# A decoder layer on one core: the unmasked attention's scores as four 64x64 tiles of the array instead of two of 128x64

**Profiler page.** One profiled execution on the slowest core, in us unless ns is written; L12 is line 12 of the kernel. 1 busy time (PEld: TensorE's weight loads), 2 busy tenths in 40 slices (PEclk: granted clock), 3 DMA queues, 4 the chain that ended last, 5 costly groups with the idle time before them and its releaser, 6 DMA issues.

```text
span 573.3 us, 14237 instructions
## 1 busy us (share of the span) xinstructions
PE 454.9 (79%) x5348; PEld 286.1 (50%) x5348; DVE 388.3 (68%) x1093; ACT 247.9 (43%) x430; POOL 112.1 (20%) x116
## 2 busy tenths in 40 slices
PE   2376449948999699969996999969996999697683
PEld 1134214624656556645664666645565556553452
DVE  6827414765757894779667876789578955782685
ACT  2151125325562456425643555444643565144261
POOL 9201120240011302140024001221204011300001
PEclk9998759996999899979999899989998999798998
DMA  6633223321143213421242124221432002200001
GB/s 218 188 114 115 83 75 105 117 79 54 60 129 94 74 57 120 126 68 36 85 142 73 41 85 129 80 73 56 129 110 73 2 22 75 74 0 22 1 0 38
DMA packets 45065, 46.20 MB, mean 81 GB/s; under 512 B 6368, under 2 KB 40288, under 8 KB 44896
## 3 DMA queue, kind: packets, MB, share of 16 engines
q1 hardware_dynamic: 45024, 45.64, 25.5%
HBM read 34.87 MB, written 10.49 MB: 79 GB/s over the span
## 4 chain that ended last, share of the span: by engine, by line
PE 58%; DVE 20%; issue 6%; ACT 6%; DMA 4%; POOL 3%; SPq 2%; DVEq 0%; POOLq 0%; ACTq 0%
PE bank L558 10%; PE bank L469 10%; PE bank L505 6%; PE bank L533 5%; PE bank L461 5%; PE bank L512 5%; PE bank L432 4%; PE bank L433 3%; PE bank L434 3%; DVE x L988 3%; DVE neg_maxA L949 2%; PE bank L455 2%; DVE ctx_n L969 2%; PE bank L524 2%; DVE stats L978 2%
## 5 line engine op out<-in xcount | busy, mean ns | idle before, releaser
L788 ACT ACTIVATE probs<-bank 128x512 f32<-128x512 f32 x128 | 72.7, 594 | 60.9 <-PE bank L469 59.8
L558 PE MATMUL bank<-w,act_h 128*128 128x128 f32 x512 | 75.8, 298 | 4.7 <-DVE moe_sum L1065 2.5
L558 PEld LDWEIGHTS bank<-w,act_h 128*128 128x128 f32 x512 | 68.5, 207 | 18.8 <-issue 10.3
L804 ACT ACTIVATE act_h<-bank 128x512 f32<-128x512 f32 x72 | 42.0, 594 | 65.6 <-PE bank L434 64.7
L1065 DVE SCALAR_TENSOR_TENSOR moe_sum<-bank,gate,moe_sum 128x128 f32<-128x128 f32 x224 | 62.8, 344 | 3.3 <-PE bank L558 2.5
L461 PE MATMUL bank<-masks 128*128 128x512 bf16 x128 | 50.4, 394 | 12.2 <-DMA q_rowsB<-split_B 6.6
L938 DVE SCALAR_TENSOR_TENSOR roped<-bank,bias_s,rows 128x512 f32<-128x512 f32 x32 | 23.9, 748 | 43.5 <-PE bank L434 43.5
L949 DVE TENSOR_REDUCE neg_maxB<-bank 128x8 f32<-128x512 f32 x64 | 41.5, 689 | 15.6 <-PE bank L469 14.1
L512 PE MATMUL bank<-probs,den_ones 128*32 128x128 f32 x1024 | 51.4, 273 | 0.0
L383 POOL TENSOR_TENSOR rope_sum<-roped 128x512 f32<-128x512 f32 x16 | 20.3, 1267 | 144.9 <-DVE roped L938 144.9
L949 DVE TENSOR_REDUCE neg_maxA<-bank 128x8 f32<-128x512 f32 x64 | 40.5, 686 | 6.1 <-PE bank L469 5.5
(11 more groups left out here) (154 smaller groups left out, 896.5 us busy)
## 6 DMA issues: line engine op xcount, KB each, us to landing
q_rowsA<-split_A SPq DMA_DIRECT2D x24, 128.0 KB
k_blockA<-split_A SPq DMA_DIRECT2D x96, 32.0 KB
k_rowsA<-split_A SPq DMA_DIRECT2D x24, 128.0 KB
q_blockA<-split_A SPq DMA_DIRECT2D x96, 32.0 KB
k_blockB<-split_B SPq DMA_DIRECT2D x96, 32.0 KB
k_rowsB<-split_B SPq DMA_DIRECT2D x24, 128.0 KB
q_rowsB<-split_B SPq DMA_DIRECT2D x24, 128.0 KB
q_blockB<-split_B SPq DMA_DIRECT2D x96, 32.0 KB
```

What stands on the lines that cost most here:

```text
L558: mm = pe.matmul(out_bank[:, t * P:(t + 1) * P], source[:, t * P:(t + 1) * P], w[:, W_2 + e, :], start=True, stop=True)
L788: act.activation(probs[:, t % 2, half * 512:half * 512 + 512], t_bank[half][:, :], ACT.Exp, scale=SCALE).then_inc(probs_ready[a], 1)
```

**Timings so far.**

| what | value |
|---|---|
| median of 3 runs | 580.68 us (577.34 to 580.73) |
| span of the profiled execution | 573.3 us |
| TensorE matmuls busy | 454.9 us (79%) |
| VectorE busy | 388.3 us (68%) |
| ScalarE busy | 247.9 us (43%) |
| chain that ended last | PE 58%, DVE 20%, issue 6%, ACT 6%, DMA 4% |
| matmuls of t_scores A (L469) | 256 of 128x256, 22.1 us busy |
| matmuls of scores A (L469) | 256 of 128x256, 24.1 us busy |

**Task.**

```python
q, k, v = (qkv[:, :, 0], qkv[:, :, 1], qkv[:, :, 2])          # attention A
scores = jnp.einsum('bihd,bjhd->bhij', q, k) * scale
weights = jax.nn.softmax(scores, axis=-1)
attn = jnp.einsum('bhij,bjhd->bhid', weights, v)
...
x = _layernorm(x + _L0_attn_ref(x, ...))
x = _layernorm(x + _L0_xattn_ref(x, ctx_1024, ctx_1024, ...))
x = _layernorm(x + _L0_ffn_ref(x, ...))
```

**Modification.** For attention A only, the stack holds two heads in 64 rows (48 rows of products, 2 of maxima), twice: rows 0 to 63 and rows 64 to 127 of the array serve different heads. A matmul has 64 rows, 64 weight columns and 128 moving columns, and there are 16 of them for a tile where there were 8. The upper half of the rows writes one bank, the lower half the other, in turn; both banks are signalled after the last round, and the next tile waits for both readers. The row transfers become six of half the size instead of three; the block transfers stay twelve. The block tensors of A halve, and the fills of rows 32 to 63 are added.

```diff
-        q_block = {a: sb("q_block" + a, [P, 4, 4, G], F16) for a in "AB"}
-        k_block = {a: sb("k_block" + a, [P, 4, 4, G], F16) for a in "AB"}
+        heads_in = {"A": 2, "B": 4}
+        q_block = {a: sb("q_block" + a, [P, 4, r, G], F16) for a, r in heads_in.items()}
+        k_block = {a: sb("k_block" + a, [P, 4, r, G], F16) for a, r in heads_in.items()}
...
             def stack_rows(a, part):
...
                 for s, hl in enumerate(order):
-                    src = scratch[a][base + hl].rearrange("(g r) t -> r g t", g=4)
-                    sp.dma_start(rows[a][32 * s:32 * s + 32], src).then_inc(done[a], 16)
+                    if a == "A":
+                        src = scratch[a][base + hl].rearrange("(z c r) t -> z r c t", z=2, c=4)
+                        for z in range(2):
+                            at = 64 * z + 16 * s
+                            sp.dma_start(rows[a][at:at + 16], src[z]).then_inc(done[a], 16)
...
             def stack_blocks(a, part):
...
+                    if a == "A":
+                        src = scratch[a][base + hl].rearrange("(z c r) t -> z r c t", z=2, c=4)
+                        for z in range(2):
+                            for x in range(2):
+                                at = 64 * z + 16 * s + 8 * x
+                                sp.dma_start(blocks[a][at:at + 8, :, x, :],
+                                             src[z, 8 * x:8 * x + 8]).then_inc(done[a], 16)
...
             def maxima(a):
                 for r in range(4):
-                    sp.dma_start(q_block[a][96 + r:97 + r, :, r, :],
+                    at, r_in = (64 * (r // 2) + 48 + r % 2, r % 2) if a == "A" else (96 + r, r)
+                    sp.dma_start(q_block[a][at:at + 1, :, r_in, :],
                                  neg_max_t[a][4 * r:4 * r + 4]).then_inc(max_stacked[a], 16)
...
+            def quarter_scores(banks, t, rows, blocks, written):
+
+                lo = t * P
+                for c in range(4):
+                    for z in range(2):
+                        row = slice(64 * z, 64 * z + 64)
+                        for b in range(2):
+                            tokens = slice(lo + 64 * b, lo + 64 * b + 64)
+                            mm = pe.matmul(banks[z][64 * b:64 * b + 64, c * P:c * P + P],
+                                           rows["A"][row, c, tokens], blocks["A"][row, c, :, tokens],
+                                           start=True, stop=True, skip_group_check=True)
+                        if c == 3:
+                            mm.then_inc(written["A"], 1)
+
             def scores(n, a, t):
+                if a == "A":
+                    if t > 0:
+                        pe.wait_ge(max_ready["A"], 8 * n + 2 * t)
...
+                    quarter_scores(score_bank, t, q_rows, k_block, scores_written)
+                    return
...
             def t_scores(n, a, t):
                 if t == 0:
                     pe.wait_ge(max_stacked[a], 64 * n + 64)
+                if a == "A":
+                    if t > 0:
+                        pe.wait_ge(probs_ready["A"], 8 * n + 2 * t)
...
+                    quarter_scores(t_bank, t, k_rows, q_block, t_written)
+                    return
...
             def fill_k_rows(a):
 
+                if a == "A":
+                    dve.memset(k_rows[a][32:64], 1.0).then_inc(zeroed[a], 1)
                 dve.memset(k_rows[a][96:128], 1.0).then_inc(zeroed[a], 1)
```

More of the change, by code:

```diff
@@ L60 @@
 ROUTER = 16
-ROWS, BLOCKS = 16 * 3, 16 * 12
-STACK = ROWS + BLOCKS
+STACK = {"A": 16 * 6 + 16 * 12, "B": 16 * 3 + 16 * 12}
 N_LOADS = 9
-ZERO_FILLS = 5
+ZERO_FILLS = {"A": 7, "B": 5}
 def decoder_layer(nc, x, x_t, ctx_t, weights, router, row_consts, v_biases, biases, c_ident, c_masks,
@@ L248, in stack_rows @@
                 for s, hl in enumerate(order):
-                    src = scratch[a][base + hl].rearrange("(g r) t -> r g t", g=4)
-                    sp.dma_start(rows[a][32 * s:32 * s + 32], src).then_inc(done[a], 16)
+                    if a == "A":
[3 more added lines that the diff above has]
+                            sp.dma_start(rows[a][at:at + 16], src[z]).then_inc(done[a], 16)
+                    else:
+                        src = scratch[a][base + hl].rearrange("(g r) t -> r g t", g=4)
+                        sp.dma_start(rows[a][32 * s:32 * s + 32], src).then_inc(done[a], 16)
             def stack_blocks(a, part):
@@ L256, in stack_blocks @@
                 for s, hl in enumerate(order):
[L257 to L260, removed]
+                    if a == "A":
[5 more added lines that the diff above has]
+                                             src[z, 8 * x:8 * x + 8]).then_inc(done[a], 16)
+                    else:
+                        src = scratch[a][base + hl].rearrange("(g r) t -> r g t", g=4)
+                        for r in range(4):
+                            sp.dma_start(blocks[a][32 * s + 8 * r:32 * s + 8 * r + 8, :, r, :],
+                                         src[8 * r:8 * r + 8]).then_inc(done[a], 16)
             def spill(a, part):
@@ L278, in step @@
                 if nxt:
-                    sp.wait_ge(scores_stacked["A"], STACK * n + STACK)
+                    sp.wait_ge(scores_stacked["A"], STACK["A"] * (n + 1))
                     carry(n)
-                    sp.wait_ge(t_stacked["A"], STACK * n + STACK)
+                    sp.wait_ge(t_stacked["A"], STACK["A"] * (n + 1))
                     carry(n)
@@ L316, in step @@
                     if b:
-                        sp.wait_ge(scores_stacked["B"], STACK * n)
+                        sp.wait_ge(scores_stacked["B"], STACK["B"] * n)
                         carry(n)
-                        sp.wait_ge(t_stacked["B"], STACK * n)
+                        sp.wait_ge(t_stacked["B"], STACK["B"] * n)
                         carry(n)
@@ L349, in _ @@
             spill("A", "k")
-            sp.wait_ge(zeroed["A"], ZERO_FILLS)
+            sp.wait_ge(zeroed["A"], ZERO_FILLS["A"])
             sp.wait_ge(spilled["A"], 32)
@@ L358, in _ @@
             stack_blocks("A", "q")
-            sp.wait_ge(zeroed["B"], ZERO_FILLS)
+            sp.wait_ge(zeroed["B"], ZERO_FILLS["B"])
             sp.sem_inc(stored, 16)
@@ L472, in half_scores @@
                 return mm
-            def scores(n, a, t):
+            def quarter_scores(banks, t, rows, blocks, written):
[10 more added lines that the diff above has]
+                            mm.then_inc(written["A"], 1)
+            def scores(n, a, t):
+                if a == "A":
+                    if t > 0:
+                        pe.wait_ge(max_ready["A"], 8 * n + 2 * t)
+                    if not isinstance(n, int):
+                        pe.sem_inc(carried, 1)
+                    quarter_scores(score_bank, t, q_rows, k_block, scores_written)
+                    return
                 for half in range(2):
@@ L583, in step @@
                 if b:
-                    pe.wait_ge(scores_stacked["B"], STACK * m + STACK)
+                    pe.wait_ge(scores_stacked["B"], STACK["B"] * (m + 1))
                     if a:
@@ L612, in step @@
                         pe.wait_ge(silu_ready, (E + 1) * k + 6)
-                    pe.wait_ge(t_stacked["A"], STACK * n + STACK)
+                    pe.wait_ge(t_stacked["A"], STACK["A"] * (n + 1))
                     t_scores(n, "A", 0)
@@ L642, in step @@
                         pe.wait_ge(expert_added, (E + 1) * k + 6)
-                    pe.wait_ge(t_stacked["B"], STACK * m + STACK)
+                    pe.wait_ge(t_stacked["B"], STACK["B"] * (m + 1))
                     t_scores(m, "B", 0)
@@ L664, in step @@
                 if nxt:
-                    pe.wait_ge(scores_stacked["A"], STACK * n + 2 * STACK)
+                    pe.wait_ge(scores_stacked["A"], STACK["A"] * (n + 2))
                     if b:
@@ L751, in _ @@
             pe.wait_ge(v_placed["A"], 2)
-            pe.wait_ge(zeroed["A"], ZERO_FILLS)
-            pe.wait_ge(scores_stacked["A"], STACK)
+            pe.wait_ge(zeroed["A"], ZERO_FILLS["A"])
+            pe.wait_ge(scores_stacked["A"], STACK["A"])
             for t in range(TILES):
@@ L756, in _ @@
             turn_maxima(0, "A")
-            pe.wait_ge(zeroed["B"], ZERO_FILLS)
+            pe.wait_ge(zeroed["B"], ZERO_FILLS["B"])
             pe.wait_ge(loaded, 16 * N_LOADS)
@@ L911, in _ @@
             hi_part("k")
-            act.wait_ge(zeroed["A"], ZERO_FILLS)
+            act.wait_ge(zeroed["A"], ZERO_FILLS["A"])
             act.wait_ge(v_written["A"], 1)
@@ L947, in maxima @@
                     dve.wait_ge(scores_written[a], 8 * n + 2 * t + half + 1)
+                    if a == "A":
+                        dve.tensor_reduce(
+                            neg_max[a][:, t, 8 * half:8 * half + 8].rearrange("p (x c) -> p c x", x=2),
+                            score_bank[half][:, :].rearrange("p (c x k) -> p c x k", c=4, k=S),
```

(6 more changed lines are left out.)

**Forecast.** TensorE was taken to set the pace where the change acts. 580.7 us + 5.5 us for eight steps + 2 us for the start is 588 us, taken as 587 us for slack at step ends; range 575 to 597 us.

**Outcome.** The kernel now needs 2.1% more time.

| | before | after |
|---|---|---|
| median | 579.01 us (574.37 to 580.73, 4 runs) | 589.67 us (588.11 to 589.70, 4 runs) |
| span of the profiled execution | 573.3 us | 587.9 us |
| TensorE matmuls busy | 454.9 us | 450.3 us |
| VectorE / ScalarE busy | 388.3 / 247.9 us | 390.0 / 248.7 us |
| mean granted clock of TensorE | 0.939 | 0.914 |

The ratio is 1.0211, 95% interval 1.0168 to 1.0255. The profiled execution of before was one of its faster ones, so the spans lie further apart (14.6 us) than the medians (10.7 us).

What follows compares the result with a forecast made beforehand.

Steps and rivals of the forecast that it cites:

- the saving on the matmuls: A's transposed scores: sixteen small matmuls at 0.48 us instead of eight at 0.56 us, about 0.8 us saved a step.
- the new waiting: Between A's score tiles: two exposed hand-overs of the exponentials and two of the maxima add about 1.5 us a step.
- TensorE sets the pace: Middle of a step: the chain of waits is almost all matmuls, a tile of A's transposed scores starting every 1.57 us.
- The cycle: A tile of A's transposed scores: 0.48 + 1.09 + about 0.2 us, 1.77 against 1.57 us.
- A floor of 0.03 us: A's score tiles: small matmuls with own weight loads follow 0.03 us apart, so sixteen take 0.48 us.
- A net of 0.7 us: Each step: matmul time saved, 0.8 us, against about 1.5 us of added waits, +0.7 us.
- The same net for all eight steps: All eight steps of the kernel: +0.7 us net in each, +5.5 us together.
- The start: Before the first step: second k_rows fill, 1.76 us, three more row transfers, 0.43 us each; +3 us, some 2 reaching the end.
- The rival: A's score matmuls: four stream together, each tile saves 0.2 us, waits hidden; 570 us, chance of over 1% faster 0.14.

**Why the direction was right and the size too small.**

The main cause is the joint hand-over. Sixteen matmuls now fill both banks in turn, so the reader of the first bank starts only when both are full, and the next tile starts only when both are read. For A's transposed scores, the cycle of a tile becomes matmuls + two exponentials + signals, 1.68 us, where TensorE's own work had set 1.57 us. The proof is in three runs. The old kernel with this hand-over alone took 594.3 us, against 578.8 us without it. The changed kernel filled and handed over bank by bank took 582.2 us, against 589.7 us; filled in that same order but handed over jointly it took 591.3 us.

The forecast of 587 us and the way it pointed came out of the right mechanism, but in part by luck: the saving on the matmuls and the new waiting were both put too small, and the two misses nearly cancel. A middle step below is one of the four in the middle of the pipeline, and a mark is ScalarE's copy of A's turned maxima, one in each step.

Point by point:

- "TensorE sets the pace" in the middle of a step, and the hand-over would take this from it: right. After the change the chain went through the second exponential of each tile, and TensorE waited 10.5 us for A's readers in four middle steps where it had waited 0.8 us.
- The cycle was forecast as 1.77 us and measured as 1.68 us, where the last tiles had been 1.57 us apart. Matmuls and signals were each a little less than forecast: the sixteen took 0.42 us from first start to last end where I had 0.48 us, the exponentials 1.09 us as forecast, and 0.17 us was left for the pipeline and signals where I had 0.2 us.
- A floor of 0.03 us from one small matmul to the next, so that sixteen take 0.48 us: wrong. It was read off the router's matmuls, which use the whole array one after another. Of the sixteen, whose last is 0.21 us long, the starts fill 0.42 - 0.21 = 0.21 us, 0.014 us apiece on average, in rounds of four, a round every 0.05 us. The Trainium skill's page "TensorEngine Tiling (Array Packing)", section Instruction Overhead, gives each matmul about 60 cycles of overhead; at 2.4 GHz, the level granted in this stretch (1.00), that is 25 ns by estimate, and the 14 ns of this trace show that it isn't a floor between matmuls in different tiles. So TensorE's matmuls were busy 5.6 us less in four steps, 1.4 us a step (1.8, 1.7, 0.3 and 1.9 us), and not 0.8 us.
- New waiting of 1.5 us a step: too small. It was 9.7 / 4 = 2.4 us. I counted two exposed hand-overs of the exponentials and two of the maxima; the trace has three waits a step for the exponentials (12 in four steps) and two for the maxima (8 in four), of up to 0.9 us.
- A net of 0.7 us for a middle step: three of the four measured 0.9, 0.6 and 0.7 us, but the saving was about 1.8 us and the waiting 2.4 us, each about 1 us above its forecast; that the net agrees is luck. The other one measured 2.2 us, which makes the average 1.1 us. Its waits for A's readers were the same, but its matmuls were busy 54.4 us instead of 52.9 to 53.1 us: after TensorE's wait of 4.6 us for VectorE's normalised tokens, the clock granted was 0.52 of full speed from 389.5 to 394.4 us, where it was 0.81 in the like stretch of the step before. The forecast had no term for this. In the profiled executions such a step of 63.5 to 64.0 us stands once or twice in each of the four kernels with the joint hand-over, and none of the middle steps of the two without it is longer than 61.6 us; that the new waits bring it about is not shown.
- The same net for all eight steps: this was mis-sized most. The first three steps added 2.4, 1.7 and 1.2 us, 5.3 us where the forecast had 2.1 us. The waits alone don't explain it: the new waiting for A's readers was 2.0, 1.4 and 2.0 us there, less than in a middle step. In the first two, TensorE was granted 0.74 and 0.77 of full speed where it had 0.84 and 0.85, and was busy 1.4 and 3.1 us more with smaller matmuls. With each bank handed over by itself these two steps took 44.1 us at a clock of 0.74 (0.6 us less than with the change and 1.8 us more than before) and 64.4 us at 0.86 (2.6 us less than before). So 1.8 of the first step's 2.4 us stays without the joint hand-over, and whether it is the clock or the small matmuls themselves no run separates. In the second step the kernel filled bank by bank but handed over jointly took 66.9 us at 0.82, as long as before, so there the lower clock fits the 1.7 us, though it isn't shown. Each of these is one execution, and the profiled execution of the kernel before had a higher clock (0.939) than any of the 13 executions timed beside the other runs (0.914 to 0.936); the spans lie 3.9 us further apart than the medians, so a part of the 5.3 us may be no effect of the change at all.
- The start, "about +3 us, of which some 2 us should reach the end": it was 3.5 us at the first mark. The second fill of k_rows took 1.76 us and a gap of 0.48 us on the path; the gap had no term. The three more row transfers hold the queue longer: from the first row transfer to the first block transfer it is now 20.06 - 17.34 = 2.7 us, where it was 16.41 - 15.09 = 1.3 us. With the two added fills moved to GpSimd the kernel took 585.8 us and its lead of 3.35 us at the first mark was 3.8 us at the end of the span, so none of it was absorbed. What the forecast left out is that the hand-over acts here too. Before, the first mark waited for the last weights; now it waits for the maxima, which run in pairs between the matmuls (chain of waits, first line: before; the others: after).

```profile
21.46 8.81 DMA w<-in_weights
...
32.77 1.28 DVE neg_maxA L993 x2
...
34.09 1.02 PE bank L520 x4
```

With the hand-over alone put into the old kernel the first mark stood at 33.06 us instead of 31.70, though the last weights had landed earlier (29.4 us instead of 30.3); the changed kernel with a signal for each bank had it at 33.60 us instead of 35.16, in an execution whose first loads landed 0.8 us earlier than with the change. Of the 3.5 us the fills and transfers are therefore the larger part, and the hand-over some tenths of a microsecond.

- The rival, four tiles streaming together and no waits: half of it came true. The matmuls did stream so, and the waits did not vanish. The Trainium skill's page "TensorEngine Tiling (Array Packing)", section PSUM Bottleneck, says that tiling speeds up TensorE but not the evacuation of PSUM; the trace agrees, with two exponentials taking 1.09 us before and after.

Summed by the spans: 3.5 us in the start, 5.3 us in the first three steps, 4.5 us in the four middle ones and 1.3 us in the rest make the 14.6 us.

**What to carry to other kernels.**

When a producer is made faster by filling two buffers in turn, look at when each becomes ready and when each is asked back: a pair of banks that is passed on as one is a single buffer, and the cycle turns from the longer of the two sides into their sum. Matmuls that save time on the array are worth it only where the reader isn't the next link; here even with a signal for each bank the small tiles gained a middle step nothing (61.5 us against 61.4), and the kernel stayed 3.4 us behind the one before, which the later start can explain only in part in the profiled execution (1.9 us at the first mark). And count the added fills and transfers of a setup at full price when they stand on the path to the first result.

**What the runs showed of the hardware that was not expected.**

The order of the row halves hardly mattered. Filling one bank with eight matmuls in rows 0 to 63 and then the other with eight in rows 64 to 127, with no wait between them, TensorE took 0.44 us for the first sixteen of a group (timeline of the changed kernel filled and handed over bank by bank):

```profile
276.17 0.44 PE L496 MATMUL bank<-q_blockA,k_rowsA 64*64 64x128 f16 x16
```

In turn, as the change has them, it was 0.42 us; I had expected 0.43 us against about 0.3 us. As the ends of matmuls are modelled in the profile, and only a few records of each kind were looked at, what lets the second eight overlap the first is not shown. The totals with the joint hand-over, 591.3 us for one bank after the other and 589.7 us in turn, agree that little is in it.
